# FFN units with bank-opening biases, register loads a unit ahead, and one sum moved to VectorE

### What does this kernel compute?

```python
gate_scores = xf @ gate_W + gate_b
topk_scores, topk_idx = jax.lax.top_k(gate_scores, 2)
weights = jax.nn.softmax(topk_scores, axis=-1)
def expert(w1, bb1, gg1, bbe1, w2, bb2, gg2, bbe2):
    h = jax.nn.relu(_layernorm(xf @ w1 + bb1, gg1, bbe1))
    return _layernorm(h @ w2 + bb2, gg2, bbe2)
...
out = jnp.sum(weights[..., None] * exp_out, axis=1)
return (out + xf).reshape(B, N, D)
...
x = x + 0.5 * _L0_ffn_ref(_layernorm(x), ...)
x = x + _L0_attn_ref(_layernorm(x), ...)       # 16 heads, causal
x = x + 0.5 * _L0_ffn_ref(_layernorm(x), ...)
```

### Which lines change?

TensorE: the bias matmul of a product is the first of its group and opens the bank; the four biases of a unit's first products come before all four products, and so do those of the second products, each pair after its bank's wait. The experts' registers of the next unit are loaded on TensorE behind the first bank of the first and of the second products. On VectorE they are loaded one by one behind the low parts and the scaling of older units. The first of the two sums goes from GpSimd to VectorE, behind the scaling of the first products. Among the units of A, GpSimd's subtraction of the weights' low parts is cut into four pieces of 512 columns, and the key tiles are set to one by ScalarE in place of GpSimd, in steps 10 to 17 in place of 6 to 13.

```diff
@@ -399,8 +399,10 @@
 
         def experts(eng, k, s):
 
-            return [[eng.value_load(table[k][0:1, m, 2 * s + b:2 * s + b + 1], min_val=0, max_val=NEXP - 1)
-                     for m in range(2)] for b in range(2)]
+            return [[expert(eng, k, s, b, m) for m in range(2)] for b in range(2)]
+
+        def expert(eng, k, s, b, m):
+            return eng.value_load(table[k][0:1, m, 2 * s + b:2 * s + b + 1], min_val=0, max_val=NEXP - 1)
 
 
         def a0_x(i, c):
@@ -674,15 +676,14 @@
 
             def before_attention(s):
 
-                if s == 4:
-                    low_weights(wqkv, st_qkv, 3)
-                if s == 5:
-                    low_weights(wo, st_wo, 4)
-                if s == 6:
-                    eng.wait_ge(sem["pool_weights"], 4)
-                if 6 <= s < 14:
-                    m, h = (s - 6) // 4, 4 * ((s - 6) % 4)
-                    eng.memset(ks[m][:, h:h + 4, :], 1.0).then_inc(sem["keys_set"], 1)
+                if 4 <= s < 8:
+                    a = (s - 4) * 512
+                    w_, st = (wqkv, st_qkv) if s < 7 else (wo, st_wo)
+                    high, low = [v[:, :, :].rearrange("p c n -> p (c n)") for v in w_]
+                    a = a if s < 7 else 0
+                    eng.wait_ge(sem["act_setup"], 3 if s < 7 else 4)
+                    eng.tensor_tensor(low[:, a:a + 512], st[:, a:a + 512], high[:, a:a + 512].bitcast(fp32),
+                                      ALU.subtract).then_inc(sem["pool_weights"], 1)
 
             def ffn(k, s):
                 n = FIRST[k] + s
@@ -695,10 +696,8 @@
                     eng.tensor_tensor(rs1[n % 2][:, :], va1[n % 2][:, :], neghalf[:, 0:4], ALU.pow).then_inc(sem["y_rstd"], 1)
                 if 0 <= s - 3 < NU:
                     m = n - 3
+                    v = u[m % 2].rearrange("p (b k) n -> p b k n", b=2)
                     eng.wait_ge(sem["z_scaled"], at("z_scaled", m))
-                    eng.wait_ge(sem["shifted"], at("shifted", m))
-                    v = u[m % 2].rearrange("p (b k) n -> p b k n", b=2)
-                    eng.tensor_tensor(acc[m % 2], acc[m % 2], v[:, :, 0, :], ALU.add).then_inc(sem["sum_first"], 1)
                     eng.wait_ge(sem["sum_first"], at("sum_first", m))
                     eng.tensor_tensor(acc[m % 2], acc[m % 2], v[:, :, 1, :], ALU.add).then_inc(sem["summed"], 1)
                 if 0 <= s - 2 < NU:
@@ -885,6 +884,12 @@
             turn_high(0)
             for s in range(NU + 2):
                 ffn("A", s)
+                if 10 <= s < 18:
+                    m, h = (s - 10) // 4, 4 * ((s - 10) % 4)
+                    if s == 10:
+                        eng.wait_ge(sem["pool_weights"], 6)
+                    eng.activation(ks[m][:, h:h + 4, :].rearrange("p h (t s) -> p (h t) s", s=P),
+                                   ones[:, :].unsqueeze(1).broadcast_to([P, 4 * T, P]), ACT.Copy).then_inc(sem["keys_set"], 1)
 
             def exp_part(i, p, j):
                 k, kp = keys_at(i, p)
@@ -1194,31 +1199,43 @@
 
             def ffn(k, s):
                 n = FIRST[k] + s
+                ahead = 0 < s and s + 1 < NU
+                if s == 0:
+                    eng.wait_ge(sem[f"table_step_{k}"], at(f"table_step_{k}", 0))
+                    held[n] = experts(eng, k, s)
+                    held[n + 1] = experts(eng, k, s + 1)
+                if ahead:
+                    held[n + 1] = [[None, None], [None, None]]
                 if 0 <= s - 2 < NU:
                     m = n - 2
                     eng.wait_ge(sem["z_ready"], at("z_ready", m - 1))
-                    for c in range(C):
+                for c in range(C):
+                    if 0 <= s - 2 < NU:
+                        m = n - 2
                         eng.wait_ge(sem["h_high"], at("h_high", m, c + 1))
                         eng.scalar_tensor_tensor(out=hl[:, c, :], in0=tps[:, c, :], scalar=0.0,
                                                  in1=hh[m % 2][:, c, :].bitcast(fp32), op0=ALU.max,
                                                  op1=ALU.subtract).then_inc(sem["h_low"], 1)
+                    if ahead:
+                        held[n + 1][0][c] = expert(eng, k, s + 1, 0, c)
                 if 0 <= s - 3 < NU:
                     m = n - 3
                     eng.wait_ge(sem["z_factor"], at("z_factor", m))
                     eng.wait_ge(sem["summed"], at("summed", m - 2))
-                    for b in range(2):
+                for b in range(2):
+                    if 0 <= s - 3 < NU:
+                        m = n - 3
                         for j in range(2):
                             ins = eng.scalar_tensor_tensor(
                                 out=u[m % 2][:, 2 * b + j:2 * b + j + 1, :], in0=halves(zbank[:, b, :])[:, j:j + 1, :],
                                 scalar=zf[m % 2][:, 2 * b + j:2 * b + j + 1], in1=g2b[:, bass.ds(held[m][b][j], 1), :],
                                 op0=ALU.mult, op1=ALU.mult)
                         ins.then_inc(sem["z_scaled"], 1)
+                    if ahead:
+                        held[n + 1][1][b] = expert(eng, k, s + 1, 1, b)
                 if s + 1 < NU:
                     turn_low(n + 1)
                 if s < NU:
-                    if s == 0:
-                        eng.wait_ge(sem[f"table_step_{k}"], at(f"table_step_{k}", 0))
-                    held[n] = experts(eng, k, s)
                     eng.wait_ge(sem["y_rstd"], at("y_rstd", n))
                     eng.wait_ge(sem["y_turned"], at("y_turned", n - 1))
                     for b in range(2):
@@ -1228,6 +1245,12 @@
                                 scalar=rs1[n % 2][:, 2 * b + j:2 * b + j + 1], in1=g1b[:, bass.ds(held[n][b][j], 1), :],
                                 op0=ALU.mult, op1=ALU.mult)
                         ins.then_inc(sem["y_normed"], 1)
+                if 0 <= s - 3 < NU:
+                    m = n - 3
+                    v = u[m % 2].rearrange("p (b k) n -> p b k n", b=2)
+                    eng.wait_ge(sem["shifted"], at("shifted", m))
+                    eng.wait_ge(sem["z_scaled"], at("z_scaled", m))
+                    eng.tensor_tensor(acc[m % 2], acc[m % 2], v[:, :, 0, :], ALU.add).then_inc(sem["sum_first"], 1)
                 if 0 <= s - 2 < NU:
                     m = n - 2
                     eng.wait_ge(sem["base_ready"], at("base_ready", m))
@@ -1416,6 +1439,13 @@
                                            xb[n % NXB][:, b, c * P:(c + 1) * P], identf[:, :])
                 mm.then_inc(sem["b_turned"], 1)
 
+            def added(out_, lhs, rhs, last):
+                for c in range(C):
+                    for a, w in PROD:
+                        mm = eng.matmul(out_, lhs(a, c), rhs(w, c), start=False,
+                                        stop=(last and c == C - 1 and (a, w) == PROD[-1]))
+                return mm
+
             def expert_of(w, e, c):
                 return w[:, bass.ds(e, 1), c, :].rearrange("p o n -> p (o n)")
 
@@ -1427,18 +1457,23 @@
                 if s < NU:
                     if s == 0:
                         eng.wait_ge(sem[f"table_step_{k}"], at(f"table_step_{k}", 0))
-                    held[n] = experts(eng, k, s)
+                        held[n] = experts(eng, k, s)
+                    ahead = s + 1 < NU
+                    held[n + 1] = [[None, None], [None, None]]
+                    for b in range(2):
+                        eng.wait_ge(sem["y_normed"], max(0, 2 * n + b - 3 + 1))
+                        for m in range(2):
+                            eng.matmul(halves(ybank(n, b))[:, m, :], rows(held[n][b][m]), bias[:, 0, :], start=(m == 0),
+                                       stop=False)
                     eng.wait_ge(sem["b_low"], at("b_low", n))
                     for b in range(2):
-                        r = 2 * n + b - 3
-                        eng.wait_ge(sem["y_normed"], max(0, r + 1))
                         for m in range(2):
                             e = held[n][b][m]
-                            v = halves(ybank(n, b))[:, m, :]
-                            products(v, lambda a, c: xbt[a][:, (2 * c + b) * P:(2 * c + b + 1) * P],
-                                     lambda w, c: expert_of(w1[w], e, c), True)
-                            mm = eng.matmul(v, rows(e), bias[:, 0, :], start=False, stop=True)
+                            mm = added(halves(ybank(n, b))[:, m, :], lambda a, c: xbt[a][:, (2 * c + b) * P:(2 * c + b + 1) * P],
+                                       lambda w, c: expert_of(w1[w], e, c), m == 1)
                         mm.then_inc(sem["y_ready"], 1)
+                        if ahead and b == 0:
+                            held[n + 1][0] = [expert(eng, k, s + 1, 0, m) for m in range(2)]
                 if s + 1 < NU:
                     turn_unit(n + 1)
                 if 0 <= s - 1 < NU:
@@ -1460,12 +1495,19 @@
                     for b in range(2):
```

(15 more changed lines are left out.)

### What did one profiled run look like?

One profiled execution on the slowest core, in us unless ns is written; L12 is line 12 of the kernel. 1 busy time (PEld: TensorE's weight loads), 2 busy tenths in 40 slices (PEclk: granted clock), 3 DMA queues, 4 the chain that ended last, 5 costly groups with the idle time before them and its releaser, 6 DMA issues.

```text
span 2012.0 us, 44565 instructions
## 1 busy us (share of the span) xinstructions
PE 1623.8 (81%) x13288; PEld 1220.2 (61%) x13288; DVE 1300.5 (65%) x3477; ACT 1112.2 (55%) x2787; POOL 1146.2 (57%) x1798
## 2 busy tenths in 40 slices
PE   3354588899935989898999999999998729999994
PEld 3354587888833555555555555655554428888884
DVE  6755266777733766777677777777767336777774
ACT  2332255566622666666666666666665415666663
POOL 4766288877753434455444455444453335777776
PEclk9999999999967999999999999999999859999997
DMA  5231111111108766755656764756660120111110
GB/s 187 77 116 67 55 44 55 54 58 58 49 28 142 107 104 102 116 99 104 107 97 106 128 103 102 115 93 107 110 110 31 60 75 25 61 56 59 58 56 21
DMA packets 146497, 166.14 MB, mean 83 GB/s; under 512 B 16310, under 2 KB 136668, under 8 KB 146270
## 3 DMA queue, kind: packets, MB, share of 16 engines
q1 hardware_dynamic: 132046, 126.75, 32.9%
q0 software_dynamic: 13440, 35.72, 5.7%
q10 hardware_dynamic: 784, 0.81, 0.1%
HBM read 100.75 MB, written 63.25 MB: 82 GB/s over the span
## 4 chain that ended last, share of the span: by engine, by line
PE 55%; DVE 11%; issue 10%; POOL 9%; ACT 8%; DMA 4%; DVEq 2%; SPq 1%; POOLq 0%; ACTq 0%
PE bank L1367 18%; PE bank L1527 8%; PE bank L1511 6%; PE bank L1491 5%; PE bank L1555 4%; ACT space L904 4%; DVE bm L1266 3%; PE bank L1374 3%; PE bank L1359 2%; PE bank L1452 2%; PE bank L1493 2%; DVEq L402 1%; PE bank L1440 1%; POOL rs L710 1%; POOL sorted L595 1%
## 5 line engine op out<-in xcount | busy, mean ns | idle before, releaser
L1266 DVE TENSOR_REDUCE bm<-bank 128x4 f32<-128x512 f32 x640 | 435.3, 687 | 241.2 <-PE bank L1493 239.3
L904 ACT ACTIVATE space<-bank 128x512 f32<-128x512 f32 x640 | 369.8, 595 | 308.4 <-PE bank L1527 197.2
L746 POOL TENSOR_SCALAR_AFFINE_SELECT space<-space 128x256 f32<-128x256 f32 x512 | 199.7, 408 | 441.5 <-ACT space L904 440.7
L852 ACT ACTIVATE space<-bank 128x256 bf16<-128x256 f32 x560 | 207.2, 375 | 197.8 <-PE bank L1440 175.9
L1491 PE MATMUL bank<-ks,qsa 96*128 96x512 bf16 (+3 forms) x1024 | 277.2, 310 | 48.8 <-DVE bm L1266 30.5
L1511 PE MATMUL bank<-qsa,ks 99*128 99x512 bf16 (+3 forms) x1024 | 247.6, 303 | 57.6 <-ACT space L904 50.6
L1367 PE MATMUL bank<-w_h,xtO_l 128*128 x1120 | 252.2, 308 | 47.3 <-issue 25.9
L1367 PEld LDWEIGHTS bank<-w_h,xtO_l 128*128 128x128 f32 x1120 | 199.1, 196 | 61.7 <-issue 61.7
L1491 PEld LDWEIGHTS bank<-ks,qsa 96*128 96x128 bf16 x1024 | 100.7, 98 | 201.8 <-DVE bm L1266 120.5
L1226 DVE SCALAR_TENSOR_TENSOR space<-bank,rs,qsa 128x256 f32<-128x256 f32 x280 | 116.4, 477 | 156.5 <-issue 96.3
L1493 PE MATMUL bank<-mask_q,identb 128*128 128x128 bf16 x1024 | 195.8, 223 | 0.0
(11 more groups left out here) (252 smaller groups left out, 4422.0 us busy)
## 6 DMA issues: line engine op xcount, KB each, us to landing
scratch<-chunks SPq DMA_DIRECT2D x64, 384.0 KB, 2.5
qsa<-scratch SPq DMA_DIRECT2D x192, 128.0 KB, 4.7
ks<-scratch SPq DMA_DIRECT2D x192, 128.0 KB, 8.2
qsa<-sorted SPq DMA_DIRECT2D x140, 132.0 KB, 2.1
x<-out_dram SPq DMA_DIRECT2D x16, 512.0 KB, 5.4
res<-out_dram SPq DMA_DIRECT2D x16, 512.0 KB, 10.4
x<-in_L_attn_x_dram SPq DMA_DIRECT2D x6, 512.0 KB, 4.1
res<-in_L_attn_x_dram SPq DMA_DIRECT2D x5, 512.0 KB, 4.0
```

Source lines behind the costliest of these rows:

```text
L746: ins = eng.affine_select(out=v, in_=v, compare_op=ALU.is_ge, fill=0.0, base=0, pattern=[[0, 2], [1, P]], channel_multiplier=-1)
L852: ins = eng.activation(junk[:, (4 if done == "z" else 0) + 2 * b + m, :], halves(src(b))[:, m, :], ACT.Square, accum_out=dst[:, 2 * b + m: ...
L904: eng.activation(dst, v, ACT.Exp, scale=SCALE).then_inc(sem["exp_ready"], 1)
L1266: eng.tensor_reduce(dst, src, AX.X, ALU.max).then_inc(sem["block_maxima"], 1)
```

### How long did it take before?

| | |
|---|---|
| time, median of 3 (lowest to highest) | 2019.47 us (2005.67 to 2021.35) |
| profiled execution: its time, its span | 2013.68 us, 2012.0 us |
| mean granted clock of TensorE | 0.955 |
| line 701, GpSimd's first sum, 70 times | median 1279 ns |

### What happened to the run time?

The kernel now needs 1.7% more time.

The changed kernel takes 2047.29 us (median; 2041.21 to 2048.66), the kernel before 2015.62 us (median of four runs): a ratio of 1.0167, 95% interval 1.0136 to 1.0199. The profiled execution took 2041.21 us, with a span of 2039.5 us. The time went into the FFN units. From the first to the last start of the scaling of the first products there are 34 steps in each stage; a step of A went from (555.4 - 229.9) / 34 = 9.57 to (569.0 - 226.7) / 34 = 10.07 us, a step of B from (1972.8 - 1660.4) / 34 = 9.19 to (2001.3 - 1666.2) / 34 = 9.86 us. That is 17 + 23 = 40 us; the start, the attention between the stages and the end gave back 3, 8 and 1 us.

What follows compares the result with a forecast made beforehand. TensorE was taken to bound the FFN units; half to two thirds of at most 34 us from its unit heads, plus 10 us from the memset units, gave about 30 us off 2019: 1990 us, range 1969 to 2017.

Steps and rivals of the forecast that it cites:

- The step that failed: FFN units: VectorE's five blocks of 7.2 us plus the moved sum's 0.69 us and unhidden loads stay below TensorE's 9.32 us.
- The strongest way to slower: FFN units: VectorE's loads don't overlap its operations, 9.9 us a unit against 9.32, kernel about 2047 us; slower: 0.10.
- The heads of TensorE's units: FFN units: four register loads before the first product, 0.48 us of issue; at most 34 us over 70 units, partly counted.
- the floor of a unit: FFN units on TensorE: 9.32 us less 0.48 us of issue leaves 8.84 us while the number of matmuls stays.
- The memset units: Eight units of the first FFN, limited by GpSimd's 1.84 us memset at 10.56 us each; moving it to ScalarE gains 10 us.
- the forecast's two gains: FFN units: at most 34 us from TensorE's register loads and 10 us from moving GpSimd's memset, together taken as about 30 us.
- The loop of the store: FFN units: store's landing, ScalarE's wait and GpSimd's next factor, close to 9 us; one reason to count only part of 34 us.

### Why was the prediction wrong?

The forecast was 1990 us, 1969 to 2017, faster; measured were 2047 us, 1.67% slower than the kernel before.

The main cause is the place of the moved sum. On GpSimd the first sum needed only parts that VectorE had already made: it never stood waiting in its 70 units. On VectorE it stands behind the scaling of the first products, which waits for a factor from GpSimd; GpSimd's second sum waits for the first, 2.56 us in a unit, and stands ahead of the next such factor. Each unit therefore goes from GpSimd to VectorE and back before the next can pass: 9.94 us round, where TensorE had paced the units at 9.32. The runs show it from four sides. With the sum alone moved the kernel took 2068.2 us against 2013.95, and with all but the sum 2002.97. With the sum on VectorE but ahead of that wait it took 1986.29; with the sum moved down behind one more operation of VectorE, 1.9 us further behind the wait, 2165.69 and 11.58 us a unit.

**The step that failed** was "VectorE then needs some 8.2 to 8.7 us and GpSimd loses 1.28 us, so TensorE stays the limit". It adds up each engine's work and takes the largest sum; the hand-over itself it puts at nothing. VectorE was indeed busy for only 83.7 us of 100, 8.3 us of a unit of 9.95. That this lies inside the forecast's range is in part chance: about 1.0 us of it is an operation that grew (the scaled shift, 2.92 us for four against 1.91), and the register loads, which the forecast counted with 0.3 to 0.8 us, are not in it. GpSimd, relieved of 1.28 us, waited 2.56 us instead. What the forecast leaves out is that a hand-over adds an order between two queues, and that this order can close a ring, here of 9.94 us, above TensorE's 9.32. The diff shows it: the removed lines on GpSimd had their waits on older work, the added line on VectorE sits below a wait for GpSimd.

**The strongest way to slower** had the right time, 2047 us, by luck. It was to come from VectorE's register loads not hiding under its operations, 9.9 us a unit of work on VectorE; the ring happened to be as long. But in the changed kernel VectorE idles 1.26 us ahead of the scaling for GpSimd's factor, and no longer for issue; and with the sum put early and the same loads in the same places the kernel took 1986.29 us, less than before.

**The heads of TensorE's units.** The forecast had at most 34 us here, 0.48 us a unit for the register loads ahead of the first product, and took half to two thirds of it. With the sum put early it came out so while the pipeline was full: from the fifth to the 34th unit of B a step fell from (1964.68 - 1694.04) / 29 = 9.33 to (1935.50 - 1672.72) / 29 = 9.06 us, by 0.27. Over the whole of B it is 0.16 us a step (9.19 to 9.03), as the first four steps became 1.6 us longer and the last 0.9. With the sum on GpSimd the same 29 steps took 9.28 us each, a gain of 0.05 only; the rest came with GpSimd's lighter queue. The loads did not vanish on TensorE either. In their new place, behind the first of a unit's two banks of first products, they still hold it up. The chain of waits (the work that ended last, followed back at each step to what released it) of the kernel with the sum early shows it; the two loads there ran until 504.33 us:

```profile
504.20 0.29 issue
```

Issue time is 2.9% of that kernel's chain from 1780 to 1860 us, and 4.7% with the sum on GpSimd. Nor were 8.84 us the floor of a unit: with the sum early many steps took 8.66 us.

**The memset units** went as forecast, which had 10 us for eight units of A without GpSimd's memset. With the sum back on GpSimd these eight steps took 357.10 - 282.17 = 74.9 us, against 369.68 - 285.25 = 84.4 before. In the changed kernel the ring hides this, with 82.2 us.

So the forecast's two gains were there: with the sum early the kernel took 1986.29 us, near the forecast's 1990. In part that is luck too, as the start and the attention between the stages, of which the forecast had nothing, were 2 and 4 us shorter in that kernel's profile.

**The loop of the store** was named as a brake "close to 9 us" and is one: a store must land, then ScalarE may fill the tile again and take the squares, and GpSimd makes the factor and issues the next store. In the kernel before, the chain goes round it shortly ahead of the unit from which the forecast took TensorE's pace:

```profile
504.67 0.34 POOL out_dram L720
...
506.04 4.10 DMA out_dram<-space,qsa
...
515.00 0.34 POOL out_dram L720
```

That is 515.00 - 504.67 = 10.33 us with a landing of 4.10; the landings of these stores took 2.0 to 4.4 us. With GpSimd's second sum moved behind the second layer norm's factor, and so into this loop, it took 10.13 us with a landing of 2.41, and the kernel 2070.94 us; without that sum's 1.25 us it is 8.9. With the first sum on GpSimd, one landing of 4.16 us stands in the chain from 1700 to 1900 us, 2.1% of it: there the loop holds back single units.

What stays open: the attention between the stages was 8 us shorter in the changed kernel's profile (1097.2 against 1105.0 us from the last scaling of A to the first of B). In the profiles of the five kernels made from the two it took 1100.6 to 1109.3 us, so an effect of the change on it is not shown.

### What carries over to other kernels?

Before moving an operation to another engine, write down for each of the two queues what it waits for above the operation's new place and who waits below its old one: if the new engine's earlier wait is fed by the old engine's later work, the units are chained through both, however idle the engines are. Then price the ring, not the engines, from the durations in the trace. By the place of one operation on the same engine the whole change came out 28 us faster or 32 us slower than the kernel before, and placed early, the hand-over beat leaving the sum on GpSimd by 17 us (1986.29 against 2002.97). So put a handed-over operation as early as its own operands allow, above waits that it doesn't need.

### What did the runs show of the hardware?

Of two operations of VectorE and GpSimd that both read two tiles in SBUF, the one that started later was held up by the earlier. In the changed kernel the scaled shift, usually 482 ns, takes up to 1521 ns when it starts under GpSimd's second sum; each of the 64 that took over 600 ns ends 0.28 us behind that sum's end. The sum took 1372 to 1404 ns in the 59 units in which it started under a running shift, and 1269 to 1304 in the other 11:

```profile
L1259 DVE SCALAR_TENSOR_TENSOR space<-qsa,space x280: 472/482/1521, 246.4 to 2023.7; 128x256 f32<-128x256 f32 x140
```

The Trainium skill (SBUF — State Buffer, "Who interferes with whom") says that a VectorE instruction with two SBUF inputs contends with a GpSimd instruction that reads SBUF, the later one being held until the first is done. This trace agrees: the 1521 ns are about 1 us more than the shift's own time, and the sum grew only where it was the later. Of the ring's 9.94 us it makes the 0.11 us by which the sum grew; it was not what cost the time. The kernel with the sum back on GpSimd has shifts of up to 1191 ns and is faster than before, the one with the sum latest has none over 487 ns and is the slowest.

Four register loads on VectorE took less out of its queue where they began earlier. In the kernel before they began with line 1247, the low parts of the next unit's rows, at 506.88 us, and ran until 509.32; the scaling behind them started at 509.56, 2.69 us after the start of line 1247, which had itself waited for ScalarE. With the sum alone moved, the same four loads took no less, from 1799.07 to 1801.80 us, but they began 0.86 us ahead of the same operation (line 1251 there), while two of the four operations ahead of that were still to start. The scaling came 1802.11 - 1799.93 = 2.18 us after it, and the profile puts the end of that wait down to GpSimd's factor.
